# Graph layer kernel: pad rows and sums cleared by GpSimd, buckets counted in pairs, one-hots made per chunk, a first chunk of four columns

**Profile.** The page is one execution under the profiler, slowest core; times in us unless marked ns, Lnnn a source line. Parts: engine busy times, 40 slices in busy tenths (PEclk is TensorE's granted clock), DMA queues, the critical chain, the costliest instruction groups (busy, mean ns, idle before and its releaser), DMA issues.

```text
span 1304.7 us, 21792 instructions
## 1 busy us (share of the span) xinstructions
PE 650.9 (50%) x5439; PEld 538.1 (41%) x5439; DVE 738.5 (57%) x2939; ACT 351.3 (27%) x1388; POOL 872.4 (67%) x868
## 2 busy tenths in 40 slices
PE   0222121110000000016888888888888888888865
PEld 0100000000000000015777777777777777777753
DVE  8853232322212212005878888888887878788735
ACT  0221111110000000002344444444444434444332
POOL 0777777777777777767777777677677667666001
PEclk9999999999999999997868678777777777777765
DMA  8211010101000000038556555555555455457100
GB/s 285 94 42 33 23 37 17 43 10 43 11 10 11 11 10 11 10 92 304 159 145 167 158 159 158 137 152 157 155 158 153 130 152 158 130 150 141 41 1 25
DMA packets 105335, 126.58 MB, mean 97 GB/s; under 512 B 21294, under 2 KB 88844, under 8 KB 103802
## 3 DMA queue, kind: packets, MB, share of 16 engines
q1 hardware_dynamic: 70490, 69.82, 17.9%
q0 software_dynamic: 34432, 52.44, 16.4%
q10 hardware_dynamic: 288, 2.93, 0.6%
HBM read 107.55 MB, written 17.55 MB: 96 GB/s over the span
## 4 chain that ended last, share of the span: by engine, by line
POOL 32%; PE 29%; issue 15%; DVE 11%; ACTq 5%; ACT 5%; DMA 2%; SPq 1%; DVEq 0%; POOLq 0%
POOL sorted_rows L409 32%; PE psum L667 6%; PE psum L670 6%; PE psum L710 5%; ACTq L543 5%; PE psum L690 3%; PE psum L686 2%; PE psum L648 2%; PE psum L757 2%; DVE hidden L969 1%; DVE weighed L976 1%; ACT onehot_T L491 1%; ACT accs L549 1%; PE psum L651 1%; DVE own L794 1%
## 5 line engine op out<-in xcount | busy, mean ns | idle before, releaser
L423 POOL DMA_INDIRECT got<-dst_table,entries x440 | 448.4, 1019 | 182.4 <-issue 136.4
L409 POOL DMA_INDIRECT sorted_rows<-pay,addr x416 | 415.9, 1000 | 156.7 <-issue 126.5
L648 PE MATMUL psum<-ident_b,onehot 128*126 128x128 bf16 x440 | 64.3, 297 | 286.5 <-DVE onehot L959 286.4
L667 PE MATMUL psum<-window,onehot_T 125*128 125x144 bf16 x1320 | 197.0, 271 | 14.5 <-DMA window<-src_table 7.6
L670 PE MATMUL psum<-edge_w,feat_T 100*128 100x144 bf16 x1320 | 198.2, 272 | 0.0
L648 PEld LDWEIGHTS psum<-ident_b,onehot 128*126 128x126 bf16 x440 | 56.1, 212 | 288.2 <-DVE onehot L959 288.2
L969 DVE TENSOR_TENSOR hidden<-psum,got 128x288 f32<-128x288 f32 x220 | 99.7, 453 | 97.1 <-PE psum L670 78.6
L830 DVE TENSOR_TENSOR edge_rest<-edges,pay 128x256 f32<-128x256 f32 x26 | 11.0, 424 | 249.4 <-ACT pay L449 249.4
L636 PE MATMUL psum<-wp,hcT 65*128 65x480 f32 x50 | 48.5, 1073 | 180.1 <-ACT hcT L462 180.1
L667 PEld LDWEIGHTS psum<-window,onehot_T 125*128 125x128 bf16 x1320 | 122.1, 119 | 26.9 <-issue 8.2
L670 PEld LDWEIGHTS psum<-edge_w,feat_T 100*128 100x128 bf16 x1320 | 132.2, 122 | 0.0
(11 more groups left out here) (175 smaller groups left out, 996.6 us busy)
## 6 DMA issues: line engine op xcount, KB each, us to landing
window<-src_table SPq DMA_DIRECT2D x440, 108.0 KB
got<-dst_table,entries POOLq DMA_INDIRECT x440
sorted_rows<-pay,addr POOLq DMA_INDIRECT x416, 2.1
entries<-sorted_rows SPq DMA_DIRECT2D x4, 1378.0 KB, 10.9
sorted_rows<-pad_rows SPq DMA_DIRECT2D x2, 1430.0 KB, 12.1
sorted_rows<-pad_rows ACTq DMA_DIRECT2D x2, 1430.0 KB, 12.3
src_table<-tab_split SPq DMA_DIRECT2D x5, 540.0 KB
dst_table<-tab_dst SPq DMA_DIRECT2D x5, 507.8 KB
```

The costliest lines, as they stand in the source:

```text
L409: g.indirect_dma_start(sorted_rows, bass.IndirectOffsetOnAxis(ap=addr[0:lanes, c * SPAN + k:c * SPAN + k + 1], axis=0), pay[s][0:lanes, k, ...
L423: g.indirect_dma_start(got[s][:, k, :], None, dst_table, bass.IndirectOffsetOnAxis(ap=entries[:, i * OCT + k, C_DST:C_DST + 1].bitcast(U32 ...
L648: t.transpose(onehot_ps[q][:, k % QUAD, :], onehot[i % TURNED][:, k, :], ident_b[:, :])
L667: t.matmul(o, onehot_T[i % TURNED][0:LO, k, :], window[par][0:LO, k, part * H1:(part + 1) * H1], start=(part == 0), stop=False)
```

**Old kernel.**

| what | us |
|---|---|
| median of three runs | 1302.39 |
| profiled execution, its own time | 1306.51 |
| span of the profiled execution | 1304.7 |
| `src` load: issued, time to landing | 0.75, 2.5 |
| first vector operation on `src` | starts 6.77 |
| four fills issued | from 6.96 |
| first scatter | starts 30.66 |
| last scatter | ends 571.90 |
| one scatter in the quiet part, from start to start | 1.27 |
| all scatters, busy | 415.9 (x416, 1000 ns each) |
| VectorE busy, 30.6 to 75 | 38.17 of 44.40 |
| VectorE busy, 75 to 590 | 123.89 of 515.00 |
| TensorE busy, 590 to 1300 | 585.96 of 710 at a granted clock of 0.73 |

**Reference program.**

```python
h = jnp.maximum(_layernorm(x, axis=-1), 0.0)
lin_x = h @ W_lin.T + b_lin
feat = jnp.concatenate([h[src], edge_weights, h[dst]], axis=1)        # 64 + 16 + 64
hid = jax.nn.relu(feat @ W_att1.T + b_att1)
scores = (hid @ W_att2.T + b_att2)[:, 0]
m = jax.ops.segment_max(scores, src, num_segments=num_nodes)
e = jnp.exp(scores - m[src])
denom = jax.ops.segment_sum(e, src, num_segments=num_nodes)
alpha = e / denom[src]
msg = jax.ops.segment_sum(alpha[:, None] * lin_x[dst], src, num_segments=num_nodes)
...                                      # GRU gates r, z, n from h and msg
new_h = jnp.where(deg[:, None] > 0, (1.0 - z) * n + z * msg, h)
return x + new_h
```

**Change tried.** The clears of `pad_rows` and `accs` move from VectorE to GpSimd, ahead of its scatters; no part of `pad_rows` is cleared twice. The counting no longer makes the one-hots. It takes `hi` apart into a pair number `two` (0 to 12) and a weight of 1 or 512, and 13 fused operations sum the weights of each pair over the 416 columns; four small operations take the two counts out of each sum. `positions` makes the one-hots of its own chunk with one broadcast comparison. Column 0 to 3 become a chunk of their own and 4 to 15 the next one, so there are 27 chunks; the other work between chunks moves one chunk number back, which keeps it behind the same columns.

```diff
+CUTS = (0, 4) + tuple(range(SPAN, COLS + 1, SPAN))
+CHUNKS = len(CUTS) - 1
+TWOS = (HI + 1) // 2
+ODD = 512.0
-COLUMNS_AT = 2
+COLUMNS_AT = 3
...
-            sp.wait_ge(pad_rows_ready, 1)
+            sp.wait_ge(pad_rows_ready, 3)
...
         def _(pool):
             g = nc.gpsimd
+            g.memset(pad_rows[:, :, C_LOCAL].bitcast(F32), -1.0).then_inc(pad_rows_ready, 1)
+            g.memset(pad_rows[:, :, C_DST], 0).then_inc(pad_rows_ready, 1)
+            g.memset(pad_rows[:, :, 0:C_LOCAL], 0).then_inc(pad_rows_ready, 1)
+            g.memset(accs[:, :, :], 0.0).then_inc(accs_cleared, 1)
             pool.wait_ge(filled, 16 * FILLS)
             for c in range(CHUNKS):
...
-            v.memset(accs[:, :, :], 0.0)
-            v.memset(pad_rows[:, :, :], 0).then_inc(cleared, 1)
-            dve.wait_ge(cleared, 1)
-            v.memset(pad_rows[:, :, C_LOCAL].bitcast(F32), -1.0).then_inc(pad_rows_ready, 1)
             dve.wait_ge(src_in, 16)
...
-            st.link(v.tensor_copy(hi_b[:, :], hi[:, :]))
-            hi_v = hi_b[:, :].rearrange("p (c t) -> p c t", t=SPAN)
-            for b in range(HI):
-                ins = v.tensor_scalar(own[:, :, b, :], hi_v, float(b), 0.0, ALU.is_equal, ALU.add,
-                                      accum_out=cnt[:, b:b + 1])
-            ins.then_inc(counted, 1)
+            st.link(v.tensor_scalar(two[:, :], hi[:, :], 0.5, -0.25, ALU.mult, ALU.add))
+            st.link(v.tensor_scalar(two[:, :], two[:, :], MAGIC, MAGIC, ALU.add, ALU.subtract))
+            st.link(v.scalar_tensor_tensor(out=weight[:, :], in0=two[:, :], scalar=-2.0, in1=hi[:, :],
+                                           op0=ALU.mult, op1=ALU.add))
+            st.link(v.tensor_scalar(weight[:, :], weight[:, :], ODD - 1.0, 1.0, ALU.mult, ALU.add))
+            for j in range(TWOS):
+                st.mark(v.scalar_tensor_tensor(out=picked[:, j, :], in0=two[:, :], scalar=float(j), in1=weight[:, :],
+                                               op0=ALU.is_equal, op1=ALU.mult, accum_out=two_cnt[:, j:j + 1]))
+            st.sync()
+            st.link(v.tensor_scalar(odd_cnt[:, :], two_cnt[:, :], 1.0 / ODD, 0.5 / ODD - 0.5, ALU.mult, ALU.add))
+            st.link(v.tensor_scalar(odd_cnt[:, :], odd_cnt[:, :], MAGIC, MAGIC, ALU.add, ALU.subtract))
+            st.mark(v.tensor_copy(cnt[:, 1:HI:2], odd_cnt[:, 0:HI // 2]))
+            v.scalar_tensor_tensor(out=cnt[:, 0:HI:2], in0=odd_cnt[:, :], scalar=-ODD, in1=two_cnt[:, :],
+                                   op0=ALU.mult, op1=ALU.add).then_inc(counted, 1)
...
             def positions(c):
-                own_c = own[:, c, :, :]
-                flat = own_c.rearrange("p b t -> p (b t)")
-                st.link(v.tensor_tensor_scan(run_s[:, 1:1 + HI * SPAN], flat, flat, 0.0, ALU.add, ALU.max))
+                n = size(c)
+                m = HI * n
...
+                st.link(v.tensor_tensor(grid(own[:, 0:m]), const("iota")[:, 0:HI].unsqueeze(2).broadcast_to((P, HI, n)),
+                                        hi[:, span(c)].unsqueeze(1).broadcast_to((P, HI, n)), ALU.is_equal))
+                st.link(v.tensor_tensor_scan(run_s[:, 1:1 + m], own[:, 0:m], own[:, 0:m], 0.0, ALU.add, ALU.max))
...
             for c in range(CHUNKS):
                 positions(c)
                 split_edges(c)
-                if c == 1:
+                if c == 2:
                     normalise()
-                if c == 2:
+                if c == 3:
                     find_ends()
                     split_weights()
                     map_tiles()
```

More of the change, by code:

```diff
@@ L24 @@
 SPAN = 16
-CHUNKS = COLS // SPAN
+CUTS = (0, 4) + tuple(range(SPAN, COLS + 1, SPAN))
+CHUNKS = len(CUTS) - 1
+TWOS = (HI + 1) // 2
+ODD = 512.0
 QUAD = 4
@@ L141, in gnn_kernel @@
         hi = eb("hi", [P, COLS])
-        hi_b = eb("hi_b", [P, COLS], BF16)
-        own = eb("own", [P, CHUNKS, HI, SPAN], BF16)
+        two = eb("two", [P, COLS])
+        weight = eb("weight", [P, COLS])
+        picked = eb("picked", [P, TWOS, COLS], BF16)
+        two_cnt = eb("two_cnt", [P, TWOS])
+        odd_cnt = eb("odd_cnt", [P, TWOS])
+        own = eb("own", [P, HI * SPAN], BF16)
         cnt = eb("cnt", [P, HI])
@@ L150, in gnn_kernel @@
         run_s = eb("run_s", [P, 1 + HI * SPAN])
-        at_all = eb("at_all", [P, HI, SPAN])
-        at_own = eb("at_own", [P, HI, SPAN])
+        at_all = eb("at_all", [P, HI * SPAN])
+        at_own = eb("at_own", [P, HI * SPAN])
         place = eb("place", [P, SPAN])
@@ L240, in gnn_kernel @@
             "tot_T_ps", "num_ready", "upto_ps", "end_ready", "diff_ps", "past_ready", "maps_ps", "maps_ready")
-        cleared, pad_rows_ready, filled = sems("cleared", "pad_rows_ready", "filled")
+        accs_cleared, pad_rows_ready, filled = sems("accs_cleared", "pad_rows_ready", "filled")
         entries_in = sems(*[f"entries_in{n}" for n in range(1 + PIECES)])
@@ L287, in span, with size @@
         def span(c):
-            return slice(c * SPAN, (c + 1) * SPAN)
+            return slice(CUTS[c], CUTS[c + 1])
+        def size(c):
+            return CUTS[c + 1] - CUTS[c]
         def edge_piece(c):
-            return next(n for n, end in enumerate(EDGE_PIECES) if (c + 1) * SPAN <= end)
+            return next(n for n, end in enumerate(EDGE_PIECES) if CUTS[c + 1] <= end)
         def columns_of(c):
@@ L305, in scatters @@
         def scatters(s, c):
-            return 16 * SPAN * len([k for k in range(c) if k % PAYS == s])
+            return 16 * sum(size(k) for k in range(c) if k % PAYS == s)
         def unit(u):
@@ L406, in _ @@
                 pool.nop(nofuse=True)
-                for k in range(SPAN):
-                    lanes = SPARE if c * SPAN + k == FULL else P
+                for k in range(size(c)):
+                    lanes = SPARE if CUTS[c] + k == FULL else P
                     g.indirect_dma_start(
                         sorted_rows,
-                        bass.IndirectOffsetOnAxis(ap=addr[0:lanes, c * SPAN + k:c * SPAN + k + 1], axis=0),
+                        bass.IndirectOffsetOnAxis(ap=addr[0:lanes, CUTS[c] + k:CUTS[c] + k + 1], axis=0),
                         pay[s][0:lanes, k, :], None).then_inc(scattered[s], 16)
@@ L439, in _ @@
             s_ = nc.scalar
-            act.wait_ge(pad_rows_ready, 1)
+            act.wait_ge(pad_rows_ready, 3)
             for n in range(1, FILLS, 2):
@@ L448, in keep_pay @@
                 act.wait_ge(edges_in[edge_piece(c)], 16)
-                s_.activation(parts_of(pay[s])[:, :, 0, :], edges[:, span(c), :], ACT.Copy
+                n = size(c)
+                s_.activation(parts_of(pay[s])[:, 0:n, 0, :], edges[:, span(c), :], ACT.Copy
                               ).then_inc(edge_high, 1)
@@ L452, in keep_pay @@
                     act.wait_ge(addr_ready, 1)
-                s_.activation(pay[s][:, :, C_LOCAL].bitcast(F32), lo[:, span(c)], ACT.Copy)
+                s_.activation(pay[s][:, 0:n, C_LOCAL].bitcast(F32), lo[:, span(c)], ACT.Copy)
                 act.wait_ge(edge_rest_ready, c + 1)
-                s_.activation(parts_of(pay[s])[:, :, 1, :], edge_rest[:, :, :], ACT.Copy).then_inc(edge_mid, 1)
+                s_.activation(parts_of(pay[s])[:, 0:n, 1, :], edge_rest[:, 0:n, :], ACT.Copy).then_inc(edge_mid, 1)
             def keep_columns(columns):
@@ L574, in _ @@
             keep_turned(0, 1)
+            act.wait_ge(accs_cleared, 1)
             for v in range(TURNS + 4):
@@ L807, in positions @@
             def positions(c):
-                own_c = own[:, c, :, :]
-                flat = own_c.rearrange("p b t -> p (b t)")
-                st.link(v.tensor_tensor_scan(run_s[:, 1:1 + HI * SPAN], flat, flat, 0.0, ALU.add, ALU.max))
[L811 to L823, removed]
+                n = size(c)
+                m = HI * n
+                def grid(a):
+                    return a.rearrange("p (b t) -> p b t", t=n)
@@ new lines, in positions @@
+                st.link(v.tensor_tensor(grid(own[:, 0:m]), const("iota")[:, 0:HI].unsqueeze(2).broadcast_to((P, HI, n)),
+                                        hi[:, span(c)].unsqueeze(1).broadcast_to((P, HI, n)), ALU.is_equal))
+                st.link(v.tensor_tensor_scan(run_s[:, 1:1 + m], own[:, 0:m], own[:, 0:m], 0.0, ALU.add, ALU.max))
+                st.link(v.tensor_tensor(corr[:, :], nxt[:, :], run_s[:, 0:m:n], ALU.subtract))
+                st.link(v.tensor_tensor(grid(at_all[:, 0:m]), grid(run_s[:, 1:1 + m]),
+                                        corr[:, :].unsqueeze(2).broadcast_to((P, HI, n)), ALU.add))
@@ new lines, in positions @@
+                st.link(v.tensor_tensor(at_own[:, 0:m], at_all[:, 0:m], own[:, 0:m], ALU.mult))
+                st.mark(v.tensor_copy(nxt[:, :], at_all[:, n - 1:m:n]))
+                st.link(v.tensor_reduce(place[:, 0:n], at_own[:, 0:m].rearrange("p (b t) -> p t b", t=n), AX.X, ALU.add))
```

(14 more changed lines are left out.)

**After the run.** Change in run time: -0.51%.

The changed kernel took 1294.37 us, the median of 20 runs (1290.55 to 1307.76); the kernel before took 1302.60 us in 20 runs beside it (1299.97 to 1310.97). The ratio is 0.9949, with a 95% interval of 0.9926 to 0.9973. A second comparison, 7 runs on another occasion against 23 of the kernel before, gave 0.9913 (0.9880 to 0.9946). The profiled execution took 1297.19 us, with a span of 1295.4 us.

What follows compares the result with a forecast made beforehand. VectorE's chain to the first scatter, then 416 scatters on GpSimd, were taken to bound the kernel; savings of 3.2, 3.1, 1.6 and 0.6 us sum to 8.5 us, giving 1294 us, range 1290 to 1299 us.

Steps and rivals of the forecast that it cites:

- The sum: VectorE's chain up to the first scatter: all savings together bring that scatter, and the whole kernel, 8.5 us earlier.
- Reaching the end of the cast of `src`: Start of VectorE's chain: without the two clears (1.90 and 2.44 us), work on src starts about 3.2 us earlier.
- The counting: VectorE before the first positions: 13 fused passes plus small operations take about 10.1 us, winning 3.1 us.
- The first positions and packing: VectorE before the first scatter: 100 elements instead of 400 win 1.6 us, packing four columns instead of sixteen 0.6 us.
- a gap of up to a microsecond: GpSimd after four scatters covering 5.1 us: the second chunk needs about 5.1 us, a bubble of a microsecond at most.
- The comparison added per chunk: VectorE in each chunk: near 0.6 us more, falling into its 14.8 us waits.
- The fills: Copies before the first scatter: taking 12.1 to 12.3 us at the median, they end by about 20 us, before 22 us.
- The strongest way to a slower kernel: GpSimd's pad-row clears take 20 us, fills end near 33 us, time 1305 us; chance of slower by over 0.3%: 0.03.

**Why the prediction was right.**

**What made it faster.** The 416 scatters run back to back on GpSimd and everything later stands behind the last of them. The first scatter started at 23.22 us instead of 30.66, 7.4 us earlier, the last one 7.9 us earlier, and the measured gain is 8.2 us between the medians, 6.6 us by the ratio (3.5 to 9.6) and 11.3 us (7.0 to 15.7) in a second comparison. The main cause was shown by giving the start back: with the whole change in place, but GpSimd held before its first scatter until 30.69 us, the kernel took 1303.6 us, ratio 1.0006 to the kernel before (0.9969 to 1.0043). That interval is 4.8 us to either side. Held half as long, to 26.70 us, it took 5.6 us less than the kernel before (2.3 to 8.9): a part of the gain, though half and all of it are not told apart.

**The sum, 8.5 us forecast, 7.4 us measured.** Its terms were:

- Reaching the end of the cast of `src`, forecast as 3.2 us earlier from moving the clears: 1.5 us. This is the step that was mis-sized. VectorE did start 3.5 us earlier, but its first cast took 2.35 us instead of 0.36, because it was held until GpSimd had cleared `accs` (3.42 to 5.36 us). With `accs` cleared by VectorE mostly in its idle time before `src` lands, the cast took 0.31 us and the first scatter started at 21.48 us, 1.74 us earlier still.
- The counting, forecast as 3.1 us less: from `hi` to the counts it took 9.3 us after and 13.2 before, 3.9 us less. The error was to add up lengths: 13 passes of 588 ns take 6.76 us, not 7.5, since they start 0.51 us apart, as the 25 passes before the change already did. Counted singly with all else changed, the first scatter came 3.9 us later.
- The first positions and packing, forecast 1.6 and 0.6 us: 1.6 and 0.5 us. With 16 columns in the first chunk the first scatter came 2.7 us later, of which 0.3 us is the comparison over 400 elements instead of 100.

The two main errors, 1.7 us too much and 0.8 us too little, left the sum about 1 us too high.

**What might have taken it back.** The forecast allowed a gap of up to a microsecond behind the four scatters of the small first chunk. It did not come, though narrowly: the second payload was ready at 27.5 us, 0.9 us before the fourth scatter ended, and from the first payload to its scatter it had taken 0.86 us. The fifth scatter followed the fourth after the usual 0.30 us, and with or without the small chunk the gain at the first scatter was still there at the last. The comparison added per chunk fell into VectorE's waits, as forecast. The fills, the four copies that must land before the first scatter, were forecast to end by 20 us, 2 us ahead of a first scatter at 22 us. They were nearer than the reasoning had them. The forecast used the median of the four, 12.1 to 12.3 us, where the first scatter waits for the last: 16.2 us in the kernel before. Issued at 3.5 us they ended near 20.6 us, 1.8 us ahead of the first payload; with all clears left on VectorE and the other edits kept they landed at 23.95 us and were what the first scatter waited for. So moving the clears was needed for more than the 1.5 us it shows: with the clears left on VectorE, any further gain in the counting would have stopped at the fills. With `accs` alone cleared by VectorE the fills landed near 20.5 us and the first payload was ready at 20.6 us, so there the two paths are level again.

**The strongest way to a slower kernel**, a GpSimd that takes 20 us for its clears and so delays the fills, did not happen. It cleared 2640 columns in 2.39 us, where VectorE took 2.44 us for 2860. GpSimd's clears did cost time, but in another engine.

**The end itself.** It follows the last scatter only on the average. The shift of the last scatter against the kernel before and the difference in time by the ratio, for each timed kernel:

```
whole change                          -7.9 us     -6.6 and -11.3 us
held until 30.69 us                   -1.4        +0.8
held until 26.70 us                   -4.4        -5.6
accs cleared by VectorE               -9.7        -11.9
all clears on VectorE                 -5.4        -10.2
counted singly                        -3.4, -4.2  +0.5, -3.7
```

The deviations run from -4.8 to +3.9 us, with a mean of -0.5 us over the eight. They go with the clock that TensorE is granted: two traces of one and the same program had the last scatter at 564.3 us, mean granted clocks of 0.850 and 0.840, and spans of 1295.4 and 1307.4 us. Over the 20 runs of the changed kernel, time and mean granted clock have a correlation of -0.86: the lower the clock, the longer the time. It holds between the kernels too: in the seven comparisons for which the clocks of both kernels are known, the deviation and the difference in mean clock to the kernel before have a correlation of -0.92, from 0.002 more clock at -4.8 us (all clears on VectorE) to 0.004 less at +3.9 us (counted singly, first time). Whether these edits move the clock by themselves, or the runs merely drew it so, stays open. So a forecast of the gain is good to a few us here, however well the first 30 us are worked out, and a median inside a microsecond of the forecast is partly luck.

**What to carry to other kernels.**

Work moved off a busy engine onto an idle one may still hold the first: look at what the receiving engine does at the moment in which the critical operations run, and put the work where the first engine itself waits, if there is such a place. A stage that waits for several transfers waits for the last of them, so read the longest landing and not the median. Where a later stage spreads by more than 10 us with the granted clock, judge a change of a few us by the place in the trace that it moves (here the first and the last scatter), and confirm it by giving it back.

**What the runs showed of the hardware.**

A clear on GpSimd holds up some operations of VectorE and not others. Under clears of 1.94 us a cast took 2.35 us (0.31 to 0.41 with no clear ahead of it), a tensor-scalar operation 1.93 to 2.07 us (0.17 to 0.38), a copy 1.60 us (0.20), while tensor-tensor operations kept their 0.47 us. Where one clear of `accs` or of the unused buffer follows another, the held operation got in between the two in all three cases seen, and the one behind it waited for the next clear. The Trainium skill, "SBUF — State Buffer", section "Who interferes with whom", says that copies, casts and tensor-scalar operations can enter modes that take the pair of ports shared with GpSimd, that whichever engine issues first keeps the pair for its whole instruction, and that a tensor-tensor operation is in the way only of a GpSimd instruction that reads. By that section the trace agrees in which operations were held and which were not.

Who comes first cannot be told from the starts of the rows (the profile calls its spans on POOL rough). In eight traces of kernels in which GpSimd clears `accs`, the row of the cast starts at 3.06 to 3.33 us, while the clear of the pad rows still runs (until about 3.48 us) and before the row of the clear of `accs` (3.42 us). In seven of them the cast still ended only at about 5.6 us, behind the clear of `accs`. Why it did not get in between these two clears stays open.

In the eighth the cast began at 3.30 us and did get in. It took 0.41 us, the clear of `accs` 2.17 us instead of 1.94, the operation behind the cast 2.07 us, and the first scatter started at 23.04 us instead of 23.22: the cost is that of the clear, whichever operation pays it.
